# Feed-forward weights scaled on GpSimd instead of ScalarE, four pieces kept staged, cross attention's weights loaded later, orders rewritten

### Which function is being tuned?

```python
x = layernorm(x + self_attn(x))           # differential: two softmaxes of 16 channels a head, p1 v - lambda p2 v, RMS norm, Wo
x = layernorm(x + cross_attn(x, ctx))     # 16 heads; keys and queries are channels x positions, scores 512 x 512 a head
x = layernorm(x + ffn(x))                 # x: 16 x 256 x 512

def ternary_quant(w):                     # of each feed-forward matrix (2048 x 512)
    scale = mean(abs(w)) + 1e-8
    return clip(round(w / scale), -1, 1) * scale
def ffn(x): return (silu(x @ q(W_up).T) * (x @ q(W_gate).T)) @ q(W_down).T
```

### Which lines change?

`WR` moves from ScalarE's to GpSimd's list and becomes a two-operation tensor_scalar. The first pass now takes the pieces in another order, beginning with piece 4 and ending with pieces 0 to 3; the absolute values of those last four are written to a part of `w8` that is still free, so that the pieces stay in the staging buffers and the second pass loads 20 pieces instead of 24. `LWX` goes behind the first tokens, the context and the first operands. The order lists of all engines are rewritten.

```diff
 "sp":
-        LWX XT:0 XC:0 LWO OPS:0.1.0.1 OPS:0.1.0.0 OPS:0.1.1.1 XT:1 OPS:0.1.1.0 T:0.1.0-1 WD:0-1 T:0.1.2 LOADX:0 WD:2-4
...
-        WD:37-39 T:1.2.1 WD:40-43 T:1.2.2-3 WD:44-47 FN:0.0-1 FN:1.0-1
+        XT:0 XC:0 LWO OPS:0.1.0.1 OPS:0.1.0.0 LWX XT:1 OPS:0.1.1.1 T:0.1.0 LOADX:0 OPS:0.1.1.0 LOADX:1 T:0.1.1-2
...
+        WD:37 T:1.2.1 WD:38 T:1.2.2 WD:39-40 T:1.2.3 WD:41-43 FN:0.0-1 FN:1.0-1
 "act":
-        W:0 XS:0 W:1-4 QK:0.0-2 CS:0 BS QK:0.3 W:5 VV:0.0-1 W:6 S:0.1.0.0-1 S:0.1.1.0 XS:1 S:0.1.1.1 S:0.1.2.0
...
-        S:1.1.12.0-1 S:1.1.13.0 AVE:1.1.9 WR:0 S:1.1.13.1 AVE:1.1.10 S:1.1.14.0-1 WR:1-2 AVE:1.1.11 S:1.1.15.0-1 WQ:0
+        XS:0 W:0-3 QK:0.0 W:4 QK:0.1-2 CS:0 W:5 QK:0.3 BS W:6 XS:1 VV:0.0-1 S:0.1.0.0-1 QK:1.0 S:0.1.1.0-1 S:0.1.2.0-1
...
+        S:0.2.0.0-1 AVE:1.1.15 S:0.2.1.0-1 S:0.2.2.0 AT:1.0 S:0.2.2.1 S:0.2.3.0-1 S:0.2.4.0-1 S:0.2.5.0-1 AT:1.1 WQ:0
 "pool":
-        CSL:0 W:5-6 SUB:0.1.0 XSL:1 SUB:0.1.1-9 R1B:0.0 SUB:0.1.10 R1N:0.0 SUB:0.1.11 R1B:0.1 SUB:0.1.12 R1N:0.1
...
-        CSL:1 VONES:1 LN2S:0.0-1 LN2S:1.0-1 FV:0.0-1 FV:1.0-1
+        CSL:0 W:5 XSL:1 W:6 SUB:0.1.0-9 R1B:0.0 SUB:0.1.10-12 R1N:0.0 R1B:0.1 R1N:0.1 SUB:0.1.13-15 SUB:1.1.0-1
...
+        R1B:1.1 SUB:1.1.11-15 R1N:1.1 VONES:0-1 R1B:1.2 R1N:1.2 R1B:1.3 R1N:1.3 WR:0-3 LN1S:1.0 WR:4 LN1S:1.1 WR:5-7
+        CSL:1 WR:8-18 LN2S:0.0-1 WR:19-23 LN2S:1.0-1 FV:0.0-1 FV:1.0-1
+def piece_of(load):
+
+    return divmod((load + STAGES) % W_ALL if load < W_ALL else load + STAGES - W_ALL, W_PIECES)
+
+
+def load_of(i):
+
+    return W_ALL - STAGES + i
 
 
 def keys(eng, *kinds):
@@ -309,6 +319,7 @@
         av = area_act[:, 7680:8192]
 
         w8 = sb("w8", [P, 3, 8192], f8)
+        abs_out = [w8[:, 1 + i // 2, i % 2 * 4 * WCOLS:(i % 2 + 1) * 4 * WCOLS].bitcast(f32) for i in range(STAGES)]
 
         wa_h = sb("wa_h", [P, 4 * KB * D], f16)
         wa_l = sb("wa_l", [P, 4 * KB * D], f16)
@@ -407,7 +418,7 @@
         sums_total = Signal(sem("sums_total"), keys("dve", "WSP"))
         scale_full = Signal(sem("scale_full"), keys("pe", "WSP"))
         scale_done = Signal(sem("scale_done"), keys("dve", "WSC"))
-        rounded = Signal(sem("rounded"), keys("act", "WR"))
+        rounded = Signal(sem("rounded"), keys("pool", "WR"))
         quantised = Signal(sem("quantised"), keys("act", "WQ"))
         v_ones = Signal(sem("v_ones"), keys("pool", "VONES"))
         xt_in = Signal(sem("xt_in"), keys("sp", "XT"), 16)
@@ -529,16 +540,15 @@
                 elif kind == "WD":
 
                     i = s[1]
-                    n = 3 * W_PIECES
                     if i == 0:
                         sp.wait_ge(w_lo_pool.sem, w_lo_pool.at(("W", W_X)))
                     elif i == STAGES // 2:
                         sp.wait_ge(w_lo_pool.sem, w_lo_pool.at(("W", W_O)))
-                    if STAGES <= i < n + STAGES:
+                    if STAGES <= i < W_ALL:
                         sp.wait_ge(abs_done.sem, abs_done.at(("WA", i - STAGES)))
-                    elif i >= n + STAGES:
-                        sp.wait_ge(quantised.sem, quantised.at(("WQ", i - STAGES - n)))
-                    w, piece = divmod(i % n, W_PIECES)
+                    elif i >= W_ALL:
+                        sp.wait_ge(quantised.sem, quantised.at(("WQ", i - W_ALL)))
+                    w, piece = piece_of(i)
                     sp.dma_start(w_stage[i % STAGES], w_ffn[w, :, piece * WCOLS:(piece + 1) * WCOLS])\
                         .then_inc(w_in[i % STAGES].sem, 16)
                 elif kind == "OPS":
@@ -861,22 +871,14 @@
                 elif kind == "WA":
                     i = s[1]
                     act.wait_ge(w_in[i % STAGES].sem, w_in[i % STAGES].at(("WD", i)))
-                    act.activation(w_stage[i % STAGES], w_stage[i % STAGES], ACT.Abs,
-                                   accum_out=part_sums[:, i // W_PIECES, i % W_PIECES:i % W_PIECES + 1])\
+                    w, piece = piece_of(i)
+                    kept = i >= W_ALL - STAGES
+                    act.activation(abs_out[i % STAGES] if kept else w_stage[i % STAGES], w_stage[i % STAGES], ACT.Abs,
+                                   accum_out=part_sums[:, w, piece:piece + 1])\
                         .then_inc(abs_done.sem, 1)
-                elif kind == "WR":
-
-                    i = s[1]
-                    if i == 0:
-                        act.wait_ge(scale_done.sem, scale_done.at(("WSC",)))
-                    n = 3 * W_PIECES + i
-                    w = i // W_PIECES
-                    act.wait_ge(w_in[n % STAGES].sem, w_in[n % STAGES].at(("WD", n)))
-                    act.activation(w_stage[n % STAGES], w_stage[n % STAGES], ACT.Copy, scale=inv_sc[:, w:w + 1], bias=ROUND)\
-                        .then_inc(rounded.sem, 1)
                 elif kind == "WQ":
                     i = s[1]
-                    n = 3 * W_PIECES + i
+                    n = load_of(i)
                     w, piece = divmod(i, W_PIECES)
                     act.wait_ge(rounded.sem, rounded.at(("WR", i)))
                     act.activation(w8[:, w, piece * WCOLS:(piece + 1) * WCOLS], w_stage[n % STAGES], ACT.Sign,
@@ -1050,6 +1052,16 @@
                     dst = attn_heads(q)
                     pool.tensor_tensor(dst, dst, rrms[:, q % 2, :].rearrange("p (t h) -> p t h", t=TB).unsqueeze(3)
                                        .to_broadcast([P, TB, 4, 32]), ALU.mult).then_inc(heads_normed.sem, 1)
+                elif kind == "WR":
+
+                    i = s[1]
+                    if i == 0:
+                        pool.wait_ge(scale_done.sem, scale_done.at(("WSC",)))
+                    n = load_of(i)
+                    w = i // W_PIECES
+                    pool.wait_ge(w_in[n % STAGES].sem, w_in[n % STAGES].at(("WD", n)))
+                    pool.tensor_scalar(w_stage[n % STAGES], w_stage[n % STAGES], inv_sc[:, w:w + 1], ROUND, ALU.mult, ALU.add)\
+                        .then_inc(rounded.sem, 1)
                 elif kind in ("LN1S", "LN2S"):
                     tb = s[2]
                     pool.wait_ge(var_done.sem, var_done.at(s))
```

More of the change, by code:

```diff
@@ L55 @@
 W_PIECES = D * E // P // WCOLS
+W_ALL = 3 * W_PIECES
 W_V, W_O, W_X = KB, KB + 1, KB + 2
@@ L79 @@
[L79 to L83, removed]
@@ L114 @@
[L114 to L117, removed]
+        QKP:0.0.0-1 QKP:0.1.0-1 QKP:0.2.0-1 QKP:0.3.0-1 BT VVP:0.0.0 A:0.1.0-1 VVP:0.1.0 VVP:0.0.1 A:0.1.2-4 T:0.1.0
+        A:0.1.5-7 VVP:0.1.1 A:0.1.12 S:0.1.0.0 T:0.1.1 A:0.1.13-14 A:0.1.8 QKP:1.0.0 S:0.1.0.1 A:0.1.15 A:0.1.9
@@ new lines @@
+        QKP:1.0.1 A:0.1.10-11 S:0.1.1.0-1 A:0.1.16-17 S:0.1.2.0-1 T:0.1.2 AV:0.1.0 S:0.1.3.0-1 QKP:1.1.0 A:0.1.18-20
+        AV:0.1.1 S:0.1.4.0 A:0.1.21 S:0.1.4.1 S:0.1.5.0 AV:0.1.2 A:0.1.22-24 AV:0.1.3 QKP:1.1.1 T:0.1.3 A:0.1.25
+        S:0.1.5.1 S:0.1.6.0-1 S:0.1.7.0 A:0.1.26 S:0.1.7.1 A:0.1.27 AV:0.1.4 S:0.1.8.0-1 A:0.1.28 AV:0.1.5 A:0.1.29-30
+        S:0.1.9.0-1 A:0.1.31 QKP:1.2.0-1 A:1.1.0 T:0.1.4 A:1.1.1 AV:0.1.6 S:0.1.10.0-1 AV:0.1.7 A:1.1.2-4 AV:0.1.8
+        S:0.1.11.0 QKP:1.3.0 S:0.1.11.1 QKP:1.3.1 AV:0.1.9 S:0.1.12.0-1 S:0.1.13.0 A:1.1.5-7 S:0.1.13.1 S:0.1.14.0-1
@@ new lines @@
+        A:1.1.8-9 S:0.1.15.0-1 T:1.1.0 AV:0.1.10 VVP:1.0.0 A:1.1.10-11 VVP:1.0.1 A:1.1.12-14 AV:0.1.11 S:1.1.0.0
+        ATP:0.0 S:1.1.0.1 A:1.1.15 S:1.1.1.0-1 S:1.1.2.0 VVP:1.1.0-1 S:1.1.2.1 AV:0.1.12 A:1.1.16-18 AV:0.1.13 K2P:0.0
+        AV:0.1.14 T:1.1.1 AV:0.1.15 A:1.1.19-21 K2P:0.1 AV:1.1.0 S:1.1.3.0-1 S:1.1.4.0 V2P:0.0 A:1.1.22-24 S:1.1.4.1
+        S:1.1.5.0-1 AV:1.1.1 A:1.1.25-26 ATP:0.1 S:1.1.6.0 A:1.1.27-28 S:1.1.6.1 AV:1.1.2 A:1.1.29 S:1.1.7.0-1 T:1.1.2
+        AV:1.1.3 OPP:0.0 A:1.1.30 AV:1.1.4 OPP:0.1 A:1.1.31 AV:1.1.5-6 V2P:0.1 AV:1.1.7 T:1.1.3 S:1.1.8.0-1 Q2P:0.0
@@ new lines @@
+        S:1.1.9.0-1 S:1.1.10.0-1 Q2P:0.1 AV:1.1.8 A:0.2.0-1 WSP A:0.2.2-3 S:1.1.11.0-1 A:0.2.4-7 S:1.1.12.0 AV:1.1.9
+        S:1.1.12.1 S:1.1.13.0-1 AV:1.1.10 A:0.2.8-12 S:1.1.14.0-1 S:1.1.15.0 A:0.2.13-15 AV:1.1.11 S:1.1.15.1
+        A:0.2.16-17 T:0.2.0 AV:1.1.12 A:0.2.18-21 AV:1.1.13-14 S:0.2.0.0-1 S:0.2.1.0 A:0.2.22 AV:1.1.15 A:0.2.23-24
+        S:0.2.1.1 S:0.2.2.0 ATP:1.0 S:0.2.2.1 S:0.2.3.0-1 S:0.2.4.0-1 AV:0.2.1 AV:0.2.3 A:0.2.25-26 S:0.2.5.0-1
+        A:0.2.27 ATP:1.1 A:0.2.28 S:0.2.6.0-1 S:0.2.7.0 A:0.2.29-31 OPP:1.0 S:0.2.7.1 T:0.2.1 A:0.2.32-33 OPP:1.1
@@ new lines @@
+        A:0.2.34-35 S:0.2.8.0-1 S:0.2.9.0-1 AV:0.2.5 AV:0.2.7 A:0.2.36 S:0.2.10.0-1 S:0.2.11.0 A:0.2.37 S:0.2.11.1
+        Q2P:1.0 A:0.2.38 S:0.2.12.0 A:0.2.39 AV:0.2.9 A:0.2.40-42 XTP:0.0 AV:0.2.11 A:0.2.43-44 Q2P:1.1 A:0.2.45-46
+        S:0.2.12.1 S:0.2.13.0-1 A:0.2.47 S:0.2.14.0 A:0.2.48-49 S:0.2.14.1 S:0.2.15.0 A:0.2.50 V2P:1.0 T:0.2.2
+        S:0.2.15.1 A:0.2.51-52 V2P:1.1 A:0.2.53-55 K2P:1.0 S:0.2.16.0-1 A:0.2.56-57 S:0.2.17.0 A:0.2.58 AV:0.2.13
+        AV:0.2.15 A:0.2.59 S:0.2.17.1 S:0.2.18.0 A:0.2.60-61 S:0.2.18.1 A:0.2.62 K2P:1.1 A:0.2.63 A:1.2.0-1
@@ new lines @@
```

(45 more changed lines are left out.)

101 lines of the change are left out of this document (21 added, 80 removed).

### What does the profiler show before the change?

One profiled execution on the slowest core, in us unless ns is written; L12 is line 12 of the kernel. 1 busy time (PEld: TensorE's weight loads), 2 busy tenths in 40 slices (PEclk: granted clock), 3 DMA queues, 4 the chain that ended last, 5 costly groups with the idle time before them and its releaser, 6 DMA issues.

```text
span 350.0 us, 6600 instructions; the slowest of 8 cores (344.6 to 350.0 us)
## 1 busy us (share of the span) xinstructions
PE 314.0 (90%) x2496; PEld 182.9 (52%) x2496; DVE 245.4 (70%) x480; ACT 248.7 (71%) x435; POOL 122.8 (35%) x91
## 2 busy tenths in 40 slices
...
GB/s 164 275 260 126 141 121 304 140 290 227 265 253 280 93 176 56 217 69 113 68 203 2 3 174 159 180 3 0 2 60 122 60 3 0 3 0 2 60 1 60
DMA packets 17905, 41.42 MB, mean 118 GB/s; under 512 B 2897, under 2 KB 9042, under 8 KB 17490
## 3 DMA queue, kind: packets, MB, share of 16 engines
...
HBM read 33.59 MB, written 1.05 MB: 99 GB/s over the span
## 4 chain that ended last, share of the span: by engine, by line
PE 67%; DVE 10%; DMA 9%; ACT 5%; issue 4%; POOL 2%; SPq 1%; POOLq 0%; ACTq 0%; DVEq 0%
PE ps_f L598 9%; PE ps_v L736 8%; PE ps_s L716 7%; PE ps_s L799 7%; PE ps_a L691 6%; PE ps_a L799 6%; DMA area_prob<-in_wa 5%; PE ps_a L816 4%; PE ps_f L799 4%; PE ps_s L598 3%; DVE mcol L1184 3%; PE ps_a L686 3%; PE ps_s L710 3%; PE ps_s L816 2%; PE ps_v L748 2%
## 5 line engine op out<-in xcount | busy, mean ns | idle before, releaser
L948 ACT ACTIVATE area_prob<-ps_s 128x512 f32<-128x512 f32 x192 | 104.1, 616 | 15.3 <-PE ps_s L716 11.8
L1184 DVE TENSOR_REDUCE mcol<-ps_a 128x1 f32<-128x512 f32 x128 | 80.8, 683 | 9.1 <-PE ps_a L691 9.1
L1018 POOL TENSOR_TENSOR area_prob<-area_prob 128x1024 f16<-128x1024 f32 x32 | 61.1, 1931 | 9.0 <-ACT area_prob L948 9.0
L1056 POOL TENSOR_TENSOR rstd<-var,small 128x1 f32<-128x1 f32 x8 | 5.4, 677 | 134.0 <-DVE var L1088 134.0
L691 PE MATMUL ps_a<-area_ops 127*128 127x512 f16 x128 | 42.2, 382 | 3.1 <-DVE mcol L1184 2.2
L1181 DVE TENSOR_REDUCE mcol<-ps_a 128x2 f32<-128x512 f32 x64 | 40.5, 681 | 5.3 <-PE ps_a L686 5.0
L716 PE MATMUL ps_s<-area_ops 128*128 128x512 f16 x128 | 42.0, 381 | 1.3 <-ACT area_prob L948 0.5
L875 ACT ACTIVATE area_act<-area_act,small 128x1024 f32<-128x1024 f32 x24 | 27.2, 1175 | 0.0
L882 ACT ACTIVATE w<-area_act,round_col 128x1024 fp8e4<-128x1024 f32 x24 | 26.9, 1176 | 0.0
L864 ACT ACTIVATE area_act<-area_act 128x1024 f32<-128x1024 f32 x24 | 25.6, 1074 | 0.5 <-DMA area_act<-in_w_ffn 0.5
L691 PEld LDWEIGHTS ps_a<-area_ops 127*128 127x128 f16 x128 | 11.9, 97 | 26.4 <-DVE mcol L1184 17.5
...
## 6 DMA issues: line engine op xcount, KB each, us to landing
...
```

Of the source, the lines that this page charges most:

```text
L948: act.activation(prob32[t % N32][:, half * BANK:(half + 1) * BANK], bank(s), ACT.Exp, scale=SCALE)\
L1018: pool.tensor_tensor(prob_lo[t % NPL], prob32[t % N32], prob_hi[t % N32], ALU.subtract)\
L1184: dve.tensor_reduce(mcol[:, g, n:n + 1], bank_a(s), AX.X, ALU.max).then_inc(a_free.sem, 1)
```

### How fast was the old version?

| | before |
|---|---|
| time, median of 3 runs | 353.22 us (352.8 to 355.3) |
| the profiled execution, its own time | 351.78 us |
| its span, slowest core | 350.0 us (cores 344.6 to 350.0) |
| granted TensorE clock | 0.985 to 0.992 |
| TensorE busy | 314.0 us, 90% |
| ScalarE busy | 248.7 us, 71% |
| VectorE busy | 245.4 us, 70% |
| GpSimd busy | 122.8 us, 35% |
| HBM read | 33.59 MB |

### What did the forecast say?

It saw TensorE waiting for loads until 16.91 us and again at 22.65, all engines nearly full from 40 to 150 us, and TensorE full from 150 to 281. Sum: 353.2 - 3.5 - 1.5 - 1 = 347.2 us, range 341.5 to 353.

### What happened to the run time?

Run time went up by 2.2%.

The change is slower. Its median is 360.93 us (360.1 to 361.49, 4 runs), that of the kernel before 354.23 us (352.8 to 355.3, 4 runs) in the same comparison; the ratio is 1.022, with a 95% interval of 1.016 to 1.028.

A forecast was written before the change was run, and what follows sets the result against it.

The forecast's parts named there:

- The new orders may close some of the gaps between 40 and 150 us: 1 us: 40 to 150 us, where no engine is full but all are near it: rewritten lists close some gaps, 1 us gained.
- 3.5 us of early start: First 40 us: 1.05 MB less ahead in the queue brings the second weight piece 4 to 5 us earlier; 3.5 kept.
- 1.5 us from a freed ScalarE: Mostly after 150 us: 24 scalings (28 us) leave ScalarE, freeing only short spells of the chain there; 1.5 us counted.
- GpSimd has room for 24 scalings: 150 to 281 us: GpSimd, busy 5.7 of 131 us, can hold 24 scalings even at 1.93 us each.
- The four transfers less are worth nothing: The four transfers that go away lie where DMA is busy for 31% or less: no gain.
- The other side, 358 us: Late cast holds ScalarE and GpSimd at softmax start; scalings slow VectorE, 24 times some 0.2 us; slower by over 1%: 0.09.

### Why was the prediction wrong?

Forecast were 347.2 us, faster; measured were 360.93 us against 354.23, slower by 2.2% (1.6 to 2.8%). The main cause is the rewritten order of self attention up to 104 us, and the largest part of it that was found is that it puts VectorE's two-input operations on SBUF beside GpSimd's subtractions. Such an operation stands until GpSimd's is done, 2.0 us instead of 0.4 to 0.7, and VectorE was on the chain of waits there: TensorE's idle time for VectorE's row maxima between 53 and 104 us grew from 0.6 to 3.8 us a core. With the old lists kept up to 104 us (the old load order with them), and the scalings on GpSimd, the kept pieces and the new lists behind that, the kernel took 353.12 us, ratio 1.001 (0.995 to 1.007). With the old lists kept only up to 54 us it took 361.53 us, so the loss lies between 54 and 104 us. With GpSimd's subtractions replaced by fills of their buffer (memset) of the same length, which hold nobody, the change took 358.26 us; of the 4.5 us by which it reached the same amount of TensorE work later at 82 us (median of the cores) 4.1 were back, and the idle time for the row maxima was 0.2 us. On the slowest core, which sets the time, the fills take back 2.7 of 6.7 us (4.5 us where the old start was kept in both), on the median of the eight cores 3.8 of 5.7. The kernel before gained nothing by it (352.63 us, ratio 1.000).

- **"The new orders may close some of the gaps between 40 and 150 us: 1 us" is the step that failed.** They opened gaps: TensorE was busy for 93.5 instead of 99.6 of those 110 us. The prediction said itself that all four engines were nearly full there (91 to 99.6 of 110 us). That is where a list that collides costs most, and it priced the new lists only with a small gain. The trace of the kernel before had the collision in it: its squaring step took 1.23 us at 62.76 us beside a subtraction, and 0.42 us where it stood alone.
- **3.5 us of early start, from loading cross attention's weights later.** The mechanism came, the amount did not stay. TensorE began 1.2 us earlier, the first exponential came 3.2 us earlier (median of the cores, 40.0 against 43.2 us), and at 62 us the change was 1.6 us behind. That this isn't the fault of the late load was shown by giving the change the old start up to 54 us: 361.53 us. At most 1.5 to 1.8 us of the early start can have lasted, on the median core (354.4 us against 356.2 with the old start, 350.6 against 352.1 with fills in both); on the slowest core it was 0.7 us or less than nothing.
- **1.5 us from a freed ScalarE.** Not seen. From 168 us on the distance stays at 6 to 7 us: TensorE is full in both, as the prediction said for 150 to 281 us. But the time there is ScalarE's too, once the lists count on it: with the 24 scalings put back into ScalarE's new list the kernel took 376.4 us.
- **GpSimd has room for 24 scalings.** Right, 1,165 ns each. Their order is another matter: put into the old lists behind self attention they had ScalarE wait for 7.3 us on one core, and the kernel took 362.51 us, with TensorE's granted clock down to 0.78 to 0.98 from 150 to 180 us where it was 1.00 before.
- **The four transfers less are worth nothing.** Nothing speaks against it: HBM reads fell by 2.1 MB in stretches where the transfers had room.
- **The other side, 358 us** (the late split of cross attention's weights eats the early start, and the scalings on GpSimd slow VectorE). It came close in time and had half of the mechanism. VectorE is indeed slowed by GpSimd, but hardly by the scalings (one or two held operations a core, 0.5 to 0.8 us each); the subtractions that were there already do it, because they now meet VectorE's steps. The late split of cross attention's weights, the other half, isn't the cause.

What stays open: with fills in both kernels the change is still 5.6 us slower, 4.4 us with the old start. Of the 5.6 us some 4 are a wider spread of the cores (the slowest 5.8 us above the median core, against 1.6), whose cause no run shows, and 1.4 us lie on the median core; with the old start these are 2.9 us. With the old start and fills TensorE waits between 53 and 104 us for 1.1 us a core on transfers of operands and maxima and for 1.7 us on low halves of queries and keys from VectorE, in the kernel before with fills for 0.1 us and not at all. The transfers of low halves around 58 to 67 us take 2.4 to 3.0 us in it, about as before, so it would be the place of these steps and not their length; no run moved them alone.
